# Adding expert rows to the residual with accumulating DMA transfers instead of engine additions

## The diff under test

The loads into idle SBUF and all the additions by engines go. GpSimd issues transfers from `returned` in HBM to the residual in SBUF that add to what is there, one per image and choice. The second choice of an image waits until its first has landed; the statistics, or the store, wait for both.

```diff
+def add_returned(k, pool, choices, s_back):
+
+    src = k.returned[0:N * choices, :].rearrange("(t p k) c -> p t (k c)", p=P, k=choices)
+    for c in range(choices):
+        for b in range(B):
+            tiles = slice(b * TPB, (b + 1) * TPB)
+            if c:
+                pool.wait_ge(s_back[b].h, s_back[b].base + 16 * c)
+            pool.dma_start(k.x[:, tiles, :], src[:, tiles, c * C:(c + 1) * C], accum_op=ALU.add).then_inc(s_back[b].h, 16)
...
-            @block.sync
-            def _(sp):
-                for b in range(B):
-                    sp.dma_start(back[b], src[:, b * TPB:(b + 1) * TPB, :]).then_inc(s_back[b].h, 16)
-
-        if involution:
             @block.gpsimd
             def _(pool):
-                involution.make_gather(pool)
-
-        if choices == 2:
-            @block.gpsimd
-            def _(pool):
-                for b in range(B):
-
-                    pool.wait_ge(s_back[b].h, s_back[b].base + 16)
-                    pool.tensor_tensor(back[b][:, :, 0:C], back[b][:, :, 0:C], back[b][:, :, C:2 * C],
-                                       ALU.add).then_inc(s["choices_added"].h, 1)
+                add_returned(k, pool, choices, s_back)
+                if involution:
+                    involution.make_gather(pool)
...
-                if choices == 2:
-                    dve.wait_ge(*when("choices_added", b + 1))
-                elif choices:
-                    dve.wait_ge(s_back[b].h, s_back[b].base + 16)
                 if choices:
-                    ch.link(dve.tensor_tensor(k.x[:, tiles, :], k.x[:, tiles, :], back[b][:, :, 0:C], ALU.add))
+                    dve.wait_ge(s_back[b].h, s_back[b].base + 16 * choices)
                 for t in range(b * TPB, (b + 1) * TPB):
                     ch.note(dve.bn_stats(k.stats[:, t, :], k.x[:, t, :]))
...
+        @block.gpsimd
+        def _(pool):
+            add_returned(k, pool, 2, s_each)
 
         @block.sync
         def _(sp):
             for b in range(B):
-                sp.dma_start(buf[b // 4][:, b % 4], src[:, b * TPB:(b + 1) * TPB, :]).then_inc(s_each[b].h, 16)
-            for b in range(B):
-                sp.wait_ge(s_add.h, 2 * (b + 1))
+                sp.wait_ge(s_each[b].h, s_each[b].base + 32)
                 sp.dma_start(dst[:, b * TPB:(b + 1) * TPB, :], k.x[:, b * TPB:(b + 1) * TPB, :]).then_inc(s_out.h, 16)
             sp.wait_ge(s_out.h, 16 * B)
-
-        @block.vector
-        def _(dve):
-            for b in range(B):
-                dve.wait_ge(s_each[b].h, s_each[b].base + 16)
-                xs = k.x[:, b * TPB:(b + 1) * TPB, :]
-                for c in range(2):
-                    dve.tensor_tensor(xs, xs, buf[b // 4][:, b % 4, :, c * C:(c + 1) * C], ALU.add).then_inc(s_add.h, 1)
-                    dve.wait_ge(s_add.h, 2 * b + c + 1)
```

More of the change, by code:

```diff
@@ L252, in norm_mixer @@
     choices = FFN[layer - 1]["K"] if layer else 0
-    names = ("choices_added", "norm_step", "root_ready", "rstd_ready", "norm_most", "norm_rest",
+    names = ("norm_step", "root_ready", "rstd_ready", "norm_most", "norm_rest",
              "turned", "turned_copied", "border_cleared")
@@ L257, in norm_mixer @@
     padded = layer <= 1
-    per = min(choices, 1) + TPB
+    per = TPB
     ch4 = k.ch[:].rearrange("p (b h w) -> p b h w", b=B, h=34)
@@ L302, in _ @@
                 ch = Chain(dve, s["norm_step"], s["norm_step"].base + b * per)
-                tiles = slice(b * TPB, (b + 1) * TPB)
-                if choices == 2:
-                    dve.wait_ge(*when("choices_added", b + 1))
-                elif choices:
-                    dve.wait_ge(s_back[b].h, s_back[b].base + 16)
                 if choices:
-                    ch.link(dve.tensor_tensor(k.x[:, tiles, :], k.x[:, tiles, :], back[b][:, :, 0:C], ALU.add))
+                    dve.wait_ge(s_back[b].h, s_back[b].base + 16 * choices)
                 for t in range(b * TPB, (b + 1) * TPB):
@@ L387, in norm_mixer @@
     for b in range(B):
-        s_back[b].base += 16 if choices else 0
-    if choices == 2:
-        k.advance(choices_added=B)
+        s_back[b].base += 16 * choices
     if layer == 0:
@@ L2356, in finish @@
     nc = k.nc
-    s_add, s_out = k.sem("last_added"), k.sem("stored")
-    src = k.returned[:].rearrange("(t p k) c -> p t (k c)", p=P, k=2)
+    s_out = k.sem("stored")
     dst = k.out.rearrange("b h w c -> (b h w) c").rearrange("(t p) c -> p t c", p=P)
[L2360 to L2363, removed]
+    s_each = [k.sem(f"rows_back{b}") for b in range(B)]
+    with nc.Block() as block:
+        @block.gpsimd
+        def _(pool):
+            add_returned(k, pool, 2, s_each)
         @block.sync
```

## The computation

```python
# first block: one choice, weighted by its probability
y_tok = ybuf[idx, pos_g] * (prb * kept)[:, None]
# the others: two choices (shown: the last block)
top_probs, top_idx = jax.lax.top_k(probs, 2)
...
return jnp.einsum('bseo,bse->bso', expert_out, dispatch)
# and the norm that follows, over the channels of each token
m = jnp.mean(v, axis=-1, keepdims=True)
s = jnp.var(v, axis=-1, keepdims=True)
return (v - m) / jnp.sqrt(s + eps)
```

## The kernel as it stood

| | |
|---|---|
| median of three runs | 2280.04 us |
| profiled execution, its own time | 2282.2 us |
| its span in the trace | 2280.4 us |
| busy: PE, DVE, ACT, POOL | 77%, 68%, 52%, 43% |
| hardware DMA queue | 92.37 MB, 153406 packets |
| software DMA queue (GpSimd's) | 59.26 MB, 29952 packets |
| HBM | 85.33 MB read, 68.79 MB written |

### Profiler output for the unedited kernel

How to read it: one execution, slowest core, us unless ns; L and a number is a source line. 1 busy time by engine, 2 the same in 40 slices (tenths; PEclk the granted TensorE clock), 3 DMA queues, 4 the chain that set the end, 5 groups by cost and what they waited for, 6 DMA issues and landing times. The chain is left out here.

```text
span 2280.4 us, 46318 instructions
## 1 busy us (share of the span) xinstructions
PE 1745.7 (77%) x10964; PEld 1375.7 (60%) x10981; DVE 1547.9 (68%) x4675; ACT 1182.5 (52%) x2659; POOL 978.5 (43%) x969
## 2 busy tenths in 40 slices
PE   1488766996488888999962776889549999888992
PEld 1133665896244343999962444767437777687992
DVE  6898887776767777655549577646485777754554
ACT  2455776895323332777754333657444444455661
POOL 0000144554014343665543277777620445566662
PEclk9799667998699999999985787889769999999996
DMA  3000102222200001232232112233431001223326
GB/s 76 1 1 13 71 29 57 65 74 79 87 14 31 26 31 55 66 96 73 69 110 80 55 52 78 75 102 102 139 127 49 26 33 38 54 74 98 91 75 225
DMA packets 183541, 153.73 MB, mean 67 GB/s; under 512 B 40290, under 2 KB 162818, under 8 KB 183358
## 3 DMA queue, kind: packets, MB, share of 16 engines
q1 hardware_dynamic: 153406, 92.37, 15.2%
q0 software_dynamic: 29952, 59.26, 7.7%
HBM read 85.33 MB, written 68.79 MB: 68 GB/s over the span
## 5 line engine op out<-in xcount | busy, mean ns | idle before, releaser
L1256 POOL DMA_INDIRECT returned<-rows_second_choice x488 | 481.8, 987 | 295.2 <-DVE rows_second_choice L1186 99.1
L1053 PE MATMUL psum<-rows_first_choice 128*128 128x128 f32 x3360 | 470.9, 281 | 7.9 <-DVE rows_first_choice L1167 7.9
L1063 PE MATMUL psum<-expert_weights,rows_first_choice 128*128 x2784 | 424.1, 288 | 47.5 <-DVE rows_second_choice L1186 11.2
L1053 PEld LDWEIGHTS psum<-rows_first_choice 128*128 128x128 f32 x3360 | 429.2, 198 | 9.8 <-DVE rows_first_choice L1167 9.7
L831 POOL DMA_INDIRECT dispatched<-rows_first_choice,slot x192 | 193.8, 1009 | 532.2 <-DVE rows_second_choice L731 479.7
L1063 PEld LDWEIGHTS psum<-expert_weights,rows_first_choice 128*128 128x128 f32 x2784 | 358.3, 196 | 85.4 <-issue 78.2
L1120 ACT ACTIVATE rows_first_choice<-psum,bias_columns 128x128 f32<-128x128 f32 x1104 | 322.2, 367 | 150.9 <-PE psum L1053 146.7
L831 POOL DMA_INDIRECT dispatched<-rows_second_choice,slot x192 | 187.1, 975 | 58.5 <-issue 58.2
L1161 DVE COPY rows_first_choice<-expert_weights 128x512 f32 (+1 forms) x272 | 106.3, 391 | 141.9 <-PE psum L1053 113.4
L1186 DVE SCALAR_TENSOR_TENSOR rows_second_choice<-psum,rows_second_choice,rows_first_choice 128x128 f32<-128x128 f32 x344 | 119.3, 347 | 86.7 <-PE psum L1063 83.8
L352 PE MATMUL psum<-identity,rows_first_choice 128*128 128x128 f32 x256 | 43.9, 331 | 173.5 <-DVE rows_first_choice L330 122.8
(11 more groups left out here) (372 smaller groups left out, 3283.7 us busy)
## 6 DMA issues: line engine op xcount, KB each, us to landing
rows_second_choice<-dispatched SPq DMA_DIRECT2D x488, 65.0 KB
expert_weights<-returned SPq DMA_DIRECT2D x12, 1024.0 KB, 10.3
rows_second_choice<-returned SPq DMA_DIRECT2D x8, 1024.0 KB, 10.7
returned<-rows_second_choice POOLq DMA_INDIRECT x488, 2.3
expert_weights<-in_L_ffn_w SPq DMA_DIRECT2D x3, 2048.0 KB, 8.2
residual<-in_x SPq DMA_DIRECT2D x8, 512.0 KB, 7.2
rows_first_choice<-returned SPq DMA_DIRECT2D x4, 1024.0 KB, 8.9
out<-residual SPq DMA_DIRECT2D x8, 512.0 KB, 6.1
```

Source lines behind the costliest of these rows:

```text
L1053: ins = pe.matmul(k.ps[:, self.PSH + u % 2, j * P:(j + 1) * P], self.wc[:, u % 2, j * P:(j + 1) * P], self.xt[:, u % 2, :], start=True, st ...
L1063: ins = pe.matmul(self.result_bank(u), self.gs[:, u % self.HB, j * P:(j + 1) * P], self.second[:, bass.ds(e, 1), j, :].rearrange("p a c -> ...
L1256: pool.indirect_dma_start(out=k.returned[0:N * self.K, :], out_offset=bass.IndirectOffsetOnAxis(ap=self.rt[:, u, C:C + 1].bitcast(I32), ax ...
```

## Expected

GpSimd's describing of 512 B pieces, about 4.7 us a transfer, was taken to bound four serial stages; 43, 43, 10 and 50 us more summed to 146, so 2426 us, lowered to 2410 us, range 2290 to 2590 us.

## Measured

The edit cost 2.7% of the run time.

The changed kernel takes 2340.81 us (median of eight runs, 2339.59 to 2344.19) against 2279.87 us for the kernel before: 61 us more, a ratio of 1.0271 with a 95% interval of 1.0259 to 1.0282. The profiled execution has a span of 2338.6 us against 2280.4 us.

A forecast was written before the change was run, and what follows sets the result against it.

The forecast's parts named there:

- Slower, because the transfers and not the additions set the stages: In the four serial stages, 56 transfers of 0.5 MB replace the additions and take longer; slower given chance 0.85.
- The price of a transfer, 4.7 us: Each accumulating transfer, 1024 pieces described by GpSimd: about 4.7 us, the middle between 1.5 and 7.9 us.
- The sum, 146 us more: Over the four stages: 43 us for each two-choice norm stage, 10 for the first, 50 for the end; 2426 us.
- The last norm stage: Ahead of the last mixer: sixteen transfers 75 us, 2 to land, 1.6 for last statistics; 79 us, 43 more.
- the one ahead of the spline layer: The spline's norm stage, of the same form as the last norm stage: another 43 us more.
- the end: After the last expert loop: 77 us for sixteen transfers and landing, 50 us more than before.
- The stores at the end: At the kernel's end: the forecast of 77 us, 50 more, counted no change for the output stores.
- The first stage, with one choice, 10 us more: First norm stage, 8 transfers: 41 us against 31.3 us before, 10 more.
- The alternative at half the rate, about 2325 us: In all four stages: accumulation only halves the transfer rate, so the kernel takes about 2325 us; no separate chance given.
- The way to a gain, 2253 us: Stages: description under 1.5 us, accumulation at plain load rate; saves 10, 8, 8 and 1 us; faster given chance 0.12.

## Afterwards

### Why the prediction was right in its direction and wrong in its size

The main cause of the loss is that the DMA engines move accumulated bytes more slowly than plain ones, and that sixteen such transfers stand in a row where little other work covers them. In the changed kernel an accumulating transfer of half a megabyte takes 2.88 us, 182 GB/s with all the DMA engines busy; the plain loads of the kernel before moved pieces of the same 512 B at 348 GB/s. A kernel with the same transfers from the same queue made plain, which leaves the additions out, moved them at 291 GB/s, 1.81 us each, and took 2273.5 us instead of 2340.8 us: 67 us for the accumulation alone, more than the whole loss of 61 us. Why the DMA engines are slower when they add, no run shows; the profile counts the same 153.73 MB before and after, so a reading of the residual by the transfers is not in these rates.

- **Slower, because the transfers and not the additions set the stages: right.** The forecast held that 16 transfers in a row would outlast the additions that they replace. In the stages ahead of a norm with two choices an image cost 3.3 us before, and costs two transfers now, 5.8 us. At the end it cost 2.7 us of loading before and 5.8 us now.
- **The price of a transfer, 4.7 us: wrong, and it is the step that failed.** The prediction took GpSimd's work of describing 1024 pieces as the pace and took the middle between the loads' 1.5 us and 7.9 us, the latter from the 987 ns of a scatter of 128 rows. GpSimd needs 1.54 us for an accumulating transfer of 1024 pieces, so a scatter's time per row says nothing of a direct transfer's piece: here it is 1.5 ns a piece against 7.7 ns a row. What set the pace was the DMA engines' own 2.88 us. With pieces of 4 KB, where GpSimd's part was 0.85 us, a transfer still took 2.48 us.
- **The sum, 146 us more, lowered to a likeliest 2410 us, 130 more, against 61 us and 2341 us measured: wrong by that price.** The last norm stage was put at 79 us and takes 52.5 (35.6 before); the one ahead of the spline layer was to lose 43 us and loses 14.6; the end was to lose 50 and loses 31. At 2.88 us, 16 transfers take 46 us instead of 75: 29 us less in each of the three, which is nearly the whole miss in the two norm stages.
- **The stores at the end, taken as unchanged: wrong, and it hid part of the miss.** The sum for the end stopped at the last addition and left the 10.0 us of stores behind it as they were. In the changed kernel the sixteen transfers took 64.0 us until the last store was issued, against 50.8 us from the first issue to the start of the last statistics in the last norm stage, with no stores beside them; 4.0 us followed. So the end misses its forecast by 19 us and not by 29.
- **The first stage, with one choice, 10 us more: wrong in sign.** It went from 31.3 to 29.7 us. VectorE needed 2.8 us an image before, 1.21 us for the addition and 1.65 us for the statistics, and came to its first image 8.8 us after the first issue. Now an image costs one transfer of 2.88 us, but the transfers start at once, while VectorE is still at earlier work, and three images have landed when it comes to them.
- **The alternative at half the rate, about 2325 us: the right mechanism, and the nearer number.** It was named in the forecast but not made the likeliest case. It lay 16 us low. Half the rate of the loads is 3.0 us for a transfer, close to the 2.88 us measured; put through the forecast's own sum, that gives about 2331 us, and the end, where that sum adds 23 us against the 31 us measured, is most of the rest.
- **The way to a gain, 2253 us: both of its conditions failed, one narrowly.** GpSimd would have to describe a transfer in under 1.5 us, and took 1.54. Accumulation would have to move at the rate of the plain loads, and did not. Nor did plain transfers of the same pieces through GpSimd's queue: with them the kernel took 2273.5 us, a gain of 5 us beside its kernel before (2278.8) and not of 27. A kernel with plain transfers in pieces of 4 KB took 2253.6 us, but at 1.28 us a transfer: that the number agrees is chance.

In the norm stages before, two engines held the 3.3 us of an image together, as this stretch of the last one shows:

```profile
1659.84 1.65 DVE L311 BATCH_NORM_STATS2 bn_stats<-residual 128x6 f32<-128x128 f32 x8
1661.41 1.69 DVE L309 TENSOR_TENSOR residual<-residual,expert_weights 128x1024 f32<-128x1024 f32 x1
1661.97 6.61 POOL L290 TENSOR_TENSOR rows_second_choice<-rows_second_choice 128x1024 f32<-128x1024 f32 x2
```

GpSimd's addition took 3.3 us and VectorE's addition and statistics 1.69 and 1.65 us, and from the third image on neither paused. When GpSimd had finished, VectorE's addition took 1.21 us.

Of the accumulating kernel's time, 31 us hang on the pieces of 512 B: with pieces of 4 KB it took 2310.3 us. That layout puts the rows on the wrong tokens, so it is no remedy here. It shows that accumulation with long pieces, too, loses 31.5 us against loads and additions by engines.

The end loses twice what a norm stage does. Before, the last additions ended at 2270.4 us and the stores had begun at 2260.0 us; now the first store is issued at 2301.44 us, the last at 2334.6 us, 4.7 us apart in the mean (33.2 us over seven), and the second-choice transfers of later images share the engines with the stores. The stores before, the stores after, and the rate after in the window from 2260 to 2325 us:

```profile
2260.00 15.80 SPq L2371 DMA_DIRECT2D out<-residual  x8
...
L2354 SPq DMA_DIRECT2D out<-residual x8: 372/372/411, 2301.4 to 2334.6; - x8
...
GB/s 0 0 0 5 0 0 0 1 130 182 165 169 176 178 180 180 182 181 182 181 182 182 182 183 181 183 182 186 202 202 201 203 202 202 202 202 202 201 202 202
```

The share of the stores in this was not tried by itself. The Trainium skill, "DMA: Bandwidth & Descriptors", section "Issuing engines are not separate DMA queues", holds that transfers issued by SyncE, ScalarE or GpSimd run on the same 16 DMA engines and interleave. The trace agrees: the rate rises only from 182 to 202 GB/s when the stores of SyncE's queue join the transfers of GpSimd's.

### What to carry to other kernels

Before engine additions are replaced by accumulating transfers, price the transfer at the DMA engines, here at about half the rate of the plain loads that it replaces, and compare it with what paces the loop now: two transfers of 2.88 us for an image's megabyte lost to 3.3 us of engine work on it, and one of 2.88 us about tied with 2.8 us of VectorE on half a megabyte. It could pay where the engines that add are the limit and the transfers run beside other work, which no run here tried; in a stage that waits for its rows it only moves the work to the slower place. The time of a scatter of 128 rows was no price for a direct transfer's pieces (7.7 ns against 1.5 ns each); find whether the issuing engine or the DMA engines are full.

### What the runs showed of the hardware

- Accumulating transfers from HBM to SBUF in float32 ran at 182 GB/s in pieces of 512 B and at 209 GB/s in pieces of 4 KB, plain ones of the same queue at 291 and 411 GB/s. Plain loads of 512 B pieces through SyncE's queue ran at 348 GB/s.
- Plain pieces of 512 B left GpSimd's queue in packets of 4 KB, 144 packets for a transfer; accumulating ones made 1040 packets, as many as their 1024 pieces and 16 more. The Trainium skill, "DMA: Bandwidth & Descriptors", section "SWDGE vs HWDGE vs iDMA", describes a packet as preferably up to 4096 B with up to 64 descriptors. The plain transfers agree with it, and the accumulating ones in short pieces do not reach it. A packet for each 512 B does not make a transfer slow by itself: SyncE's plain loads had that too (7325 for 3.70 MB) at 348 GB/s.
- GpSimd's time for a transfer of half a megabyte was 0.55 us (plain, 4 KB pieces, the median) and 0.92 us (plain, 512 B, the median), and in the later ones of a stage 0.85 us (accumulating, 4 KB) and 1.54 us (accumulating, 512 B).
- An addition of GpSimd took 2.33 us alone and 3.3 us beside VectorE's, an addition of VectorE 1.21 us alone and 1.69 us beside GpSimd's (128 x 1024 float32, in the norm stages before).
- VectorE was slower beside GpSimd's describing in the first stage. Eight copies of VectorE that took 1.61 us together before took 5.32 us; VectorE came to its first image 11.6 us after the first issue instead of 8.8 us. The loss is not all of one kind, as VectorE had been slowed before, too: a cast of it took 1.21 us beside a GpSimd operation before, and the same cast takes 0.20 us now. The two timelines, before and after:

```profile
559.41 1.06 POOL L1742 MEMSET expert_weights<- 128x1152 f32 x1 [8.73 <-POOLq L1307]
...
563.62 1.61 DVE L1720 COPY rows_second_choice<-rows_second_choice 32x72 bf16<-32x72 bf16 x8
...
568.20 1.20 DVE L309 TENSOR_TENSOR residual<-residual,expert_weights 128x1024 f32<-128x1024 f32 x1
```

```profile
559.27 5.32 DVE L1704 COPY rows_second_choice<-rows_second_choice 32x72 bf16<-32x72 bf16 x8
...
565.67 7.87 POOL L1726 MEMSET expert_weights<- 128x1152 f32 x1
...
569.73 4.71 DVE L297 BATCH_NORM_STATS2 bn_stats<-residual 128x6 f32<-128x128 f32 x24
```

The 7.87 us of the memset after are not its work. GpSimd's eight transfers ran from 558.17 for 14.30 us, to 572.47 us, and the memset ended at 573.54 us, 1.07 us later, against 1.06 us for the whole memset before. Its row starts while GpSimd is still describing, so on GpSimd a row that follows transfers can hold a wait.

The Trainium skill, "SBUF — State Buffer", section "Who interferes with whom", says that copies of VectorE can take a port pair that it shares with GpSimd, and that one then blocks the other. The slower copies fit that rule; no run here isolated it.
